# Pairs of rows summed at planned places all over an iteration of the mixture, its prologue too; expert loops unrolled; block loads and stores one per expert

## The chip, the cores and the metric

The kernel runs on one core of a Trainium2 chip. The metric is the device time of one execution in microseconds (us), as the median of three runs. Times from the trace come from one further execution, which was profiled; its time stands below beside that of the runs.

## The reference, cut to what matters

```python
def reference(x, src, dst, ...):
    x = x + gnn0(_layernorm(x), src, dst, ...)   # (A)
    x = x + ffn0(_layernorm(x)[None], ...)[0]    # (B)
    x = x + gnn1(_layernorm(x), src, dst, ...)   # (C)
    return x + ffn1(_layernorm(x)[None], ...)[0] # (D)

# gnn0: x is 6250 x 256, 200000 edges
agg = jax.ops.segment_sum(x[src_of_edge], dst_of_edge, num_segments=6250)
out = (agg + x) @ W1 @ W2 + b12
# ffn0, for each of 8 experts e, with w = softmax(mean(x) @ Wr + br) per token
h = relu(bn1(x @ W1[e]));  h = relu(bn2(h @ W2[e]));  y += w[e] * (h @ Wo[e] + bo[e])
# gnn1 starts with the projections of the normalized rows, and is an attention over the edges
```

The change lies in (A), (B) and the projections of (C). The sums over neighbours in (A) are what this text calls the pairs; the eight experts of (B) are what it calls the mixture.

## The kernel before, in words

The 6250 rows are 49 blocks of 128 nodes, in an order sorted by degree (`block_order`). The mixture takes seven blocks at a time: `mixture` has a prologue and seven iterations, i = 0 to 4 as a hardware loop (`Fori`), i = 5 and i = 6 written out.

**Pairs.** The neighbour sums are 1620 gathers. GpSimd (POOL) fetches for each 128 rows of the normalized x by index from `xn_dram`, three bf16 parts of 256 columns (`gather_rows`, L958), into a ring of 15 buffers. Two gathers make a pair. For a pair VectorE (DVE) makes two masks, three pairs ahead (`make_masks`, L989); TensorE (PE) multiplies mask and rows, six matmuls of 256 columns, into one of two PSUM banks `mix_near_ps` (`sum_rows`, L974); DVE adds both halves to the accumulator `first_acc` in SBUF, at a block number that it holds in a register (`Meetings.add_rows`, L1020). Every five pairs DVE loads ten such block numbers with one register load (`Meetings.load`, L1016). PE may not begin a pair before DVE has added the pair two before it, since there are two banks, and POOL may not refill a ring buffer before PE has read it. Engines execute their instructions in the order written, so the order of the code sets where a pair is taken, and it must be the same order on PE and on DVE.

**Where pairs are taken.** The first 300 gathers (150 pairs) are summed in `first_neighbours`, ahead of the mixture and with little else beside them. The other 1320 are taken inside `mixture`, one pair behind each product step of an expert: 15 steps per expert (`HOOKS`: 4 of the second layer, 4 of the next expert's first layer, 7 output sums), in iterations i = 0 to 4 for all eight experts, in i = 5 ten per expert for experts 0 to 5 (`LAST_HOOKS`), in i = 6 none. No pair is taken in the prologue, nor in the parts of an iteration that belong to no expert.

**An iteration.** Experts 0 to 5 first; on PE, DVE, ScalarE (ACT) and the DMA-issuing SP they are an inner hardware loop of three turns with two experts each (`experts_of`). The rest of this text calls what comes behind them the tail: the transposes and product `gin` of the next seven blocks, expert 6, the bias transposes and products, the second layer of expert 7, the transposes and gate logits of the next seven blocks, expert 7's sums, the first layer of the next iteration's expert 0, and the projections (transposes and products with `w_proj`). On DVE the gate's softmax (`gate_softmax`, L1722 to L1724) stands near the end of the tail, and `take_a` behind it.

**SP's queue.** At an iteration's start SP waits until ACT has moved the input on (`x_moved`), issues the seven loads of `mix_x_next` (L1228), waits for the projected rows of the iteration before (`rows_ready`), issues their 14 stores (L1264, L1265), and only then the next weights (L1249), each of which waits for the split of the weights that it overwrites. The block numbers come from one register load of seven registers per group (`blocks_of`, L1216). After expert 5 SP loads the accumulated sums of the next blocks (`load_h`, L1240), which needs a certain number of pairs to have been added; in i = 5 it needs all of them.

In the names below `mix_wide` is the PSUM of the two layers, `mix_turn` that of the transposes, `mix_sums` that of output sums and projections, `mix_h_high` and `mix_h_low` the two parts that ACT and DVE split an activation into.

## Time and profile before

| what | value |
|---|---|
| median of 3 runs | 6013.11 us (6006.69 to 6016.11) |
| the profiled execution's own time | 6019.24 us |
| its span | 6017.4 us |
| mean granted TensorE clock | 0.769 |
| PE busy | 4120.8 us (68%) |
| weight loads of PE (PEld) busy | 3337.1 us (55%) |
| DVE busy | 3867.5 us (64%) |
| POOL busy | 3564.5 us (59%) |
| ACT busy | 2006.7 us (33%) |
| row gathers `near_rows` on POOL | 1620, 978 ns each; 803.7 us idle before them, 404.7 of it on PE |

Busy is the time in which an engine executes; the engines work beside one another, so the shares do not add up. The span is that of the whole program; the prologue and the seven iterations of the mixture take up about 2280 us of it. The clock is a share of 2.4 GHz. Where an instruction was idle before it started, the trace gives the idle time in square brackets with what ended it; "issue" there is time for which the profile shows no wait.

### The profile page before, as it was taken

How to read it: one execution, taken by the hardware profiler on the slowest of the kernel's cores; microseconds unless marked ns; L12 is line 12 of the kernel's file. 1: busy time of each engine (PE TensorE's matmuls, PEld its weight loads, DVE VectorE, ACT ScalarE, POOL GpSimd, SP SyncE). 2: the span in 40 equal slices, each digit the busy share in tenths (PEclk: the TensorE clock that was granted, in tenths of full speed). 3: DMA queues.
4: the chain of work that ended last, by engine and by line, in shares of the span. 5: the costliest groups of instructions: out<-in, count | busy, mean ns of one | idle time of the engine just before them, and what ended most of it. 6: DMA issues, size and time to landing. Idle time of an engine off the chain costs nothing. (4 is left out here: it accounts for less than half of the span.)

```text
span 6017.4 us, 100793 instructions
## 1 busy us (share of the span) xinstructions
PE 4120.8 (68%) x20273; PEld 3337.1 (55%) x20274; DVE 3867.5 (64%) x12148; ACT 2006.7 (33%) x5887; POOL 3564.5 (59%) x3478
## 2 busy tenths in 40 slices
PE   0115656777777777787885777777777777763776
PEld 0112225656656665666674666666666666652665
DVE  8994445756657575775545666666666666645676
ACT  2210003333332333324453444444444444433221
POOL 0205774757667575775104777777777777744444
PEclk8555557989889888989896677777777777756888
DMA  2104554645555465555215666666666666691000
GB/s 72 46 18 117 158 157 132 181 146 176 157 167 174 149 181 150 172 170 153 66 45 151 156 157 157 158 156 157 157 155 160 158 157 158 157 100 61 13 12 18
DMA packets 547563, 780.03 MB, mean 130 GB/s; under 512 B 198308, under 2 KB 414731, under 8 KB 547143
## 3 DMA queue, kind: packets, MB, share of 16 engines
q0 software_dynamic: 184064, 544.81, 33.7%
q1 hardware_dynamic: 363204, 232.08, 15.7%
q8 instruction: 88, 1.44, 0.1%
q14 instruction: 207, 1.70, 0.1%
HBM read 731.35 MB, written 38.76 MB: 128 GB/s over the span
## 5 line engine op out<-in xcount | busy, mean ns | idle before, releaser
L958 POOL DMA_INDIRECT near_rows<-xn_dram,first_nodes x1620 | 1583.6, 978 | 803.7 <-PE mix_near_ps L974 404.7
L1943 POOL DMA_INDIRECT att_gathered<-rows_dram,att_cols x1664 | 1629.3, 979 | 586.7 <-issue 394.0
L2052 PE MATMUL att_sums_ps<-att_gathered,att_is_dst 128*128 128x260 f32 x3328 | 1295.4, 527 | 350.4 <-ACT att_gathered L2024 310.4
L2052 PEld LDWEIGHTS att_sums_ps<-att_gathered,att_is_dst 128*128 128x128 f32 x3328 | 771.6, 256 | 485.6 <-DVE att_is_dst L1971 343.0
L2024 ACT ACTIVATE att_gathered<-att_gathered 128x64 f32<-128x64 f32 x3328 | 872.1, 332 | 0.0
L2041 PEld LDWEIGHTS att_node_ps<-keep_node,att_to_edge 128*128 128x128 f32 x3328 | 665.6, 250 | 342.6 <-issue 254.7
L974 PE MATMUL mix_near_ps<-near_rows,near_is_src 128*128 128x256 bf16 x3960 | 600.0, 292 | 318.6 <-DVE first_acc L1020 306.9
L1020 DVE TENSOR_TENSOR first_acc<-mix_near_ps,first_acc 128x256 f32 x1320 | 556.5, 422 | 311.6 <-issue 175.1
L2041 PE MATMUL att_node_ps<-keep_node,att_to_edge 128*128 x3328 | 551.0, 275 | 221.6 <-DVE att_to_edge L1967 221.6
L974 PEld LDWEIGHTS mix_near_ps<-near_rows,near_is_src 128*128 128x128 bf16 x3960 | 358.9, 103 | 522.8 <-issue 451.9
L1522 ACT ACTIVATE mix_hidden<-mix_wide,w_bn 128x448 f32<-128x448 f32 x448 | 324.4, 724 | 941.9 <-PE mix_wide L1367 938.5
L2017 ACT ACTIVATE att_gathered<-att_scores 128x8 f32<-128x8 f32 x832 | 173.5, 209 | 1248.0 <-DVE att_scores L1988 1245.5
L1655 DVE TENSOR_TENSOR mix_h_low<-mix_hidden,mix_h_high 128x448 fp32r<-128x448 f32 x448 | 279.0, 623 | 223.3 <-ACT mix_h_high L1527 222.4
L2004 DVE TENSOR_TENSOR keep_acc<-att_sums_ps,keep_acc 128x260 f32 x832 | 350.8, 422 | 95.7 <-PE att_sums_ps L2052 95.4
L1980 DVE TENSOR_TENSOR att_terms<-att_node_ps,att_gathered 128x16 f32<-128x16 f32 x832 | 141.1, 170 | 388.1 <-DMA att_gathered<-rows_dram,att_cols 373.0
L1962 DVE TENSOR_SCALAR att_dst_in<-att_cols,keep_block_base 128x2 f32<-128x2 int32 x832 | 193.6, 233 | 298.2 <-issue 285.4
L989 DVE TENSOR_SCALAR near_is_src<-keep_lane,first_local 128x128 bf16<-128x128 bf16 x1620 | 342.7, 263 | 13.5 <-issue 10.0
L1971 DVE TENSOR_TENSOR att_is_dst<-keep_lane,att_dst_in 128x256 f32<-128x256 f32 x832 | 345.1, 415 | 0.0
L1995 DVE TENSOR_TENSOR att_gathered<-att_gathered 128x256 f32<-128x256 f32 x832 | 344.6, 414 | 0.0
L1967 DVE TENSOR_SCALAR att_to_edge<-att_rows,keep_node_id 128x256 f32<-128x256 int32 x832 | 331.2, 398 | 15.8 <-DMA att_rows<-dst_list 11.6
L974 PE MATMUL near_sums_ps<-near_rows,near_is_src 128*128 128x256 bf16 x900 | 227.9, 394 | 144.1 <-DMA near_rows<-xn_dram,first_nodes 82.9
L423 PE MATMUL prep_turn_ps<-keep_ident,prep_keys 128*128 128x128 f32 x286 | 65.2, 416 | 343.4 <-DVE prep_keys L582 324.4
(323 smaller groups left out, 7423.1 us busy)
## 6 DMA issues: line engine op xcount, KB each, us to landing
att_rows<-dst_list SPq DMA_DIRECT2D x832, 128.0 KB
mix_weights<-in_L_ffn_W SPq DMA_DIRECT2D x112, 256.0 KB
att_gathered<-rows_dram,att_cols POOLq DMA_INDIRECT x1664, 3.3
near_rows<-xn_dram,first_nodes POOLq DMA_INDIRECT x1620
mix_weights<-in_L_ffn_Wo SPq DMA_DIRECT2D x56, 256.0 KB
att_cols<-pair_list SPq DMA_DIRECT2D x832, 2.0 KB
xn_dram<-prep_parts SPq DMA_DIRECT2D x7, 1344.0 KB
rows_dram<-mix_rows SPq DMA_DIRECT2D x49, 132.0 KB
```

Source lines behind the costliest of these rows:

```text
L958: pool.indirect_dma_start(out=near.rows[:, t % RING, :], out_offset=None, in_=keep.xn_dram[:, :], in_offset=bass.IndirectOffsetOnAxis(ap=k ...
L974: last = pe.matmul(sums_ps[at // 2 % 2][:, d * D:(d + 1) * D], near.is_src[:, at % NEAR_MASKS, :], near.rows[:, at % RING, n * D:(n + 1) * ...
L989: dve.tensor_scalar(near.is_src[:, at % NEAR_MASKS, :], keep.lane16[:, :], keep.local[:, at_column(k)], None, ALU.is_equal).then_inc(near. ...
L1020: dve.tensor_tensor(here, self.sums_ps[at // 2 % 2][:, d * D:(d + 1) * D].rearrange("p (b d) -> p b d", b=1), here, ALU.add).then_inc(near ...
L1943: pool.indirect_dma_start(out=gathered[:, u, g, :], out_offset=None, in_=keep.rows_dram[:, :], in_offset=bass.IndirectOffsetOnAxis(ap=cols ...
L1967: dve.tensor_scalar(to_edge[:, m, :, :], rows[:, m, :].rearrange("p (q g) -> p g q", g=G), keep.node_id[:, blocks[u]], None, ALU.is_equal) ...
L1971: dve.tensor_tensor(is_dst[:, m, :, :], spread(keep.lane[:, :].rearrange("p (g n) -> p g n", g=1), every), spread(dst_in[:, u, :].rearrang ...
L1995: dve.tensor_tensor(row, row, spread(gathered[:, at, 0, D:ROW].rearrange("p (h o) -> p h o", o=1), [P, HEADS, DO]), ALU.mult).then_inc(lot ...
L2004: dve.tensor_tensor(here, sums_ps[u % TILES][:, 0:ROW].rearrange("p (b d) -> p b d", b=1), here, ALU.add).then_inc(added, 1)
L2024: last = act.activation(row, row, ACT.Copy, scale=gathered[:, at, 1, D + h:D + h + 1])
L2041: last = pe.matmul(node_ps[u % TILES][:, g * 2 * HEADS:(g + 1) * 2 * HEADS], to_edge[:, u % MASKS, g, :], keep.node[:, blocks[u], :].rearr ...
L2052: last = pe.matmul(sums_ps[u % TILES][:, 0:ROW], is_dst[:, u % MASKS, g, :], gathered[:, u % ASLOTS, g, 0:ROW], start=(g == 0), stop=(g == ...
```

## The change

The number of gathers stays 1620, 300 of them ahead of the mixture as before. A planner, `Plan`, gives each place in an iteration a weight (`WORK`) and spreads the pairs over the places in proportion. There are now 30 pairs in the prologue, 120 in each of i = 0 to 4 (as before), 30 in i = 5 (60 before), none in i = 6. In i = 0 to 4 this makes 69 pairs in experts 0 to 5 (90 before; 11 or 12 to an expert) and 51 in the tail (30 before): 7 in `gin`, 11 in expert 6, 5 in the biases, 3 in expert 7's second layer, 5 in the gate's transposes and logits, 4 in expert 7's sums, 4 in the first layer, 12 in the projections. In i = 5 each of experts 0 to 5 has five.

The inner hardware loop over experts 0 to 5 is unrolled on PE, DVE and ACT, and the columns of gate and batch norm that depend on the expert are constants there; SP keeps it. SP's order at an iteration's start becomes: wait for `x_moved` and `rows_ready`, then expert by expert the next weights and one block's load of `mix_x_next` and its two stores (`move_block`), each with a register load of one register; the seventh block behind expert 5, directly ahead of `load_h`. The seven loads in the prologue and the last 14 stores also take one register load per block.

```diff
-HOOKS = 15
-FIRST = 300
-LAST_HOOKS = 10
+ALONE = 300
+FIRST_HOOKS = 30
+HOOKS = 120
+LAST_HOOKS = 30
...
+WORK = {"layer": 14, "sum": 10, "turn": 12, "gin": 9, "bias_turn": 10, "bias": 7, "logits": 15, "project": 19}
...
+        total, at = sum(WORK[kind] for kind, _ in spots), 0
+        self.hooks, self.upto = hooks, {}
+        for kind, name in spots:
+            at += WORK[kind]
+            self.upto[name] = hooks * at // total
...
+    def upto(self, *spot):
+        until = self.plan.upto.get(spot, self.done)
+        for h in range(self.done, until):
+            self.emit(self.unit, h)
+        self.done = max(self.done, until)
...
                     if not last:
                         sp.wait_ge(x_moved, i + 1)
                         sp.sem_inc(pause, 1)
-                        load_x(i + 1)
                     if not first:
-                        store_rows(i - 1)
-
-                    def body(j):
+                        sp.wait_ge(rows_ready, i * 2 * SB)
+                        sp.sem_inc(pause, 1)
+
+                    def move_block(b):
+                        if not last:
+                            load_x(i + 1, b, block_at((i + 1) * SB + b))
+                        if not first:
+                            store_rows(b, block_at((i - 1) * SB + b))
+
+                    with sp.Fori(0, X0 // 2 - 1) as j:
                         for e in range(2):
                             load_next_weights(i * X0 + j * 2 + e, j * 2 + e + 1, j * 2 + e + 2)
-                    experts_of(sp, i, body)
+                            move_block(j * 2 + e)
+                    move_block(SB - 1)
...
                 def super_block(i, last=False):
-                    def body(j):
-                        for e in range(2):
-                            q, unit = i * X0 + j * 2 + e, unit_of(i, j, e)
-                            layer(q, 1, unit, 0)
-                            layer(q + 1, 0, unit, 4)
-                            sums_of_expert(q, i * S + j * SB, C_E + e * SB, unit, 8)
-                    experts_of(pe, i, body)
+                    hooks = Hooks(*unit_of(i), sum_pairs)
+                    for u in range(X0 - 2):
+                        q = i * X0 + u
+                        layer(q, 1, hooks, u)
+                        layer(q + 1, 0, hooks, u)
+                        sums_of_expert(q, i * S, C_E + u * SB, hooks, u)
...
+                    hooks.upto("gin_turn", 3)
                     for b in range(SB):
                         add_sum(x_next[:, b, :], half, c + b, b % 2)
+                        hooks.upto("gin", b)
...
                     if not last:
                         gate_shifted(i + 1, i * T, T_R1)
-                        split_h1((i + 1) * X0, unit, 11)
+                        split_h1((i + 1) * X0, hooks, 7)
                         gate_softmax(i + 1)
+                        hooks.upto("project", SB - 1)
                     take_a(i)
```

The next rows are PE's order at the end of the projections in the loop's iterations, of the kernel before (`mix_turn` transposes the normalized rows, `mix_sums` takes the projections).

```order
L1333 MATMUL mix_turn<-keep_ident,mix_rows 128x128 x2
L1328 REGISTER_ALU
L1333 MATMUL mix_turn<-keep_ident,mix_rows 128x128 x2
L1338 REGISTER_ALU
L1340 MATMUL mix_sums<-w_proj,mix_at 128x264 x2
L1340 MATMUL mix_sums<-w_proj,mix_at 128x260 x2
L1338 REGISTER_ALU
L1340 MATMUL mix_sums<-w_proj,mix_at 128x264 x2
```

The products follow the transposes with nothing between. The same place of the kernel after:

```order
L1385 MATMUL mix_turn<-keep_ident,mix_rows 128x128 x2
L1380 REGISTER_ALU
L1385 MATMUL mix_turn<-keep_ident,mix_rows 128x128 x2
L1020 REGISTER_ALU
L1026 MATMUL mix_near_ps<-near_rows,near_is_src 128x256 x3
L1020 REGISTER_ALU
L1026 MATMUL mix_near_ps<-near_rows,near_is_src 128x256 x3
L1391 REGISTER_ALU
L1393 MATMUL mix_sums<-w_proj,mix_at 128x264 x2
L1393 MATMUL mix_sums<-w_proj,mix_at 128x260 x2
L1020 REGISTER_ALU
```

PE now takes pairs there: three among and behind the transposes, of which the last stands directly ahead of the products, and nine behind the products of the blocks.

DVE's order at the end of the gate's softmax in the loop's iterations, before:

```order
L1723 RECIPROCAL mix_top<-mix_top 128x7
L1606 REGISTER_ALU
L1724 TENSOR_TENSOR mix_gate<-mix_gate,mix_top 128x56
L1739 ISA
L1740 TENSOR_REDUCE mix_a_new<-mix_rows 128x4
```

`take_a` (L1739, L1740) follows the softmax at once. And after:

```order
L1779 RECIPROCAL mix_top<-mix_top 128x7
L1660 REGISTER_ALU
L1780 TENSOR_TENSOR mix_gate<-mix_gate,mix_top 128x56
L1041 ISA
L1041 TENSOR_SCALAR near_is_src<-keep_lane,first_local 128x128
L1041 ISA
L1041 TENSOR_SCALAR near_is_src<-keep_lane,first_local 128x128
L1072 ISA
L1072 TENSOR_TENSOR first_acc<-mix_near_ps,first_acc 128x256
```

All twelve pairs that PE takes in the projections follow on DVE in one piece behind the last operation of the gate's softmax, ahead of `take_a`, which was next in line before.

SP's order where an iteration's expert loop begins, before (the last of seven loads of `mix_x_next`, then the stores):

```order
L1228 DMA mix_x_next<-in_x 128x256
L1261 ISA
L1216 ISA
L1216 TENSOR_LOAD first_block_order
L1217 ISA
L1264 ISA
L1264 DMA rows_dram<-mix_rows 128x264
L1265 ISA
L1265 DMA residual_dram<-mix_residual 128x256
L1264 ISA
```

The stores stand between the loads and the weights. And after, from the head of SP's loop over experts (its weights, then one block):

```order
L1292 ISA
L1292 DMA mix_weights<-in_L_ffn_W 128x2x256
L1289 REGISTER_ALU
L1292 ISA
L1292 DMA mix_weights<-in_L_ffn_W 128x2x256
L1292 DMA mix_weights<-in_L_ffn_Wo 128x2x256
L1270 ISA
L1270 TENSOR_LOAD first_block_order
L1271 ISA
L1264 REGISTER_ALU
L1264 DMA mix_x_next<-in_x 128x256
L1270 ISA
```

The weights' issues now stand ahead of the stores, and the loads and stores of a block come one block per expert, each with its own register load.

## Rows read from the trace of the kernel before

**Rows 1.** Busy time by stretch: five iterations, experts and tail of one, sixth, its tail.

```profile
core 0: us, PE busy (x) PEld busy (x) DVE busy (x) ACT busy (x) POOL busy (x), PEclk, DMA share, GB/s
960.40:2724.30 1763.90, 1363.58 (x8075) 1092.47 (x8075) 1153.67 (x3512) 571.64 (x955) 1179.38 (x1200) 0.89 0.56 165
1308.00:1542.10 234.10, 175.20 (x1080) 140.25 (x1081) 154.46 (x468) 72.60 (x115) 167.02 (x171) 0.89 0.61 181
1542.10:1663.60 121.50, 96.37 (x538) 77.30 (x536) 75.68 (x234) 41.06 (x75) 68.69 (x70) 0.89 0.46 134
2724.30:3003.40 279.10, 221.68 (x1258) 181.97 (x1256) 165.54 (x457) 113.11 (x190) 105.30 (x105) 0.91 0.40 114
2908.00:3003.40 95.40, 78.27 (x358) 65.98 (x356) 42.80 (x107) 40.28 (x74) 0.00 (x0) 0.82 0.11 36
```

**Rows 2.** Timeline of POOL, start, length, [idle before]; then POOL’s waits in 1345 to 1515 us.

```profile
1349.10 0.95 POOL L958 DMA_INDIRECT near_rows<-xn_dram,first_nodes  x1 [0.30 <-issue]
1350.35 0.95 POOL L958 DMA_INDIRECT near_rows<-xn_dram,first_nodes  x1 [0.30 <-issue]
...
POOL near_rows L958 <- PE mix_near_ps L974: 11.3, 37, 0.3
```

**Rows 3.** Timeline of SP’s queue: layer-one weight loads, fifth and sixth iterations’ experts.

```profile
2789.44 10.87 SPq L1249 DMA_DIRECT2D mix_weights<-in_L_ffn_W  x2
2817.86 10.88 SPq L1249 DMA_DIRECT2D mix_weights<-in_L_ffn_W  x2
...
3045.23 10.33 SPq L1249 DMA_DIRECT2D mix_weights<-in_L_ffn_W  x2
3065.37 10.40 SPq L1249 DMA_DIRECT2D mix_weights<-in_L_ffn_W  x2
```

**Rows 4.** Timeline of PE: first product of an iteration, and the sixth iteration’s turn-over.

```profile
1663.59 0.47 PE L1367 MATMUL mix_wide<-mix_h_high,mix_weights_high 128*128 128x448 f32 x1 [2.94 <-issue]
...
2912.78 3.44 PE L1333 MATMUL mix_turn<-keep_ident,mix_residual 128*128 128x128 f32 x14 [4.59 <-DMA mix_residual<-first_acc]
```

**Rows 5.** Timeline of DVE: one register load’s stall, and one pair between two other operations.

```profile
1570.27 0.99 DVE L1020 TENSOR_TENSOR first_acc<-mix_near_ps,first_acc 128x256 f32 x2 [2.44 <-issue]
...
1573.47 0.41 DVE L989 TENSOR_SCALAR near_is_src<-keep_lane,first_local 128x128 bf16<-128x128 bf16 x2
1573.79 0.98 DVE L1020 TENSOR_TENSOR first_acc<-mix_near_ps,first_acc 128x256 f32 x2
1574.69 0.70 DVE L1655 TENSOR_TENSOR mix_weights_low<-mix_weights,mix_weights_high 128x512 fp32r<-128x512 f32 x1
```

**Rows 6.** Timeline at the start of two iterations: SP’s queue, ACT and PE behind it.

```profile
1312.28 3.54 SPq L1228 DMA_DIRECT2D mix_x_next<-in_x  x7
1317.45 0.35 SPq L1264 DMA_DIRECT2D rows_dram<-mix_rows  x1
...
1326.15 1.18 SPq L1249 DMA_DIRECT2D mix_weights<-in_L_ffn_W  x2
...
1332.20 0.62 ACT L1492 CAST mix_weights_high<-mix_weights 128x512 fp32r<-128x512 f32 x1 [11.90 <-DMA mix_weights<-in_L_ffn_W]
...
3018.60 0.74 PE L1367 MATMUL mix_wide<-mix_xt_high,mix_weights_high 128*128 128x448 f32 x1 [5.98 <-ACT mix_hidden L1522]
```

**Rows 7.** Timeline of the prologue: SP’s loads, PE’s first and last steps.

```profile
912.89 4.03 SPq L1228 DMA_DIRECT2D mix_x_next<-in_x  x7
918.31 4.45 SPq L1240 DMA_DIRECT2D mix_residual<-first_acc  x7
...
924.33 1.97 PE L1333 MATMUL mix_turn<-keep_ident,mix_residual 128*128 128x128 f32 x8 [32.48 <-DMA mix_residual<-first_acc]
...
960.37 0.46 PE L1367 MATMUL mix_wide<-mix_h_high,mix_weights_high 128*128 128x448 f32 x1
```

**Rows 8.** Timeline of an iteration’s end: projections on PE, the gate on DVE.

```profile
1291.44 1.93 PE L1340 MATMUL mix_sums<-w_proj,mix_at 128*128 128x264 f32 x8
...
1294.69 0.22 DVE L1724 TENSOR_TENSOR mix_gate<-mix_gate,mix_top 128x56 f32<-128x56 f32 x1
```

More of the change, by code:

```diff
@@ L928, in landings, with __init__, expert_spots, gin_spots @@
         return (self.turn + rest // RING) * 16 + 16
-NO_UNIT = Unit(INC, None, 0, 0)
+WORK = {"layer": 14, "sum": 10, "turn": 12, "gin": 9, "bias_turn": 10, "bias": 7, "logits": 15, "project": 19}
+class Plan:
+    def __init__(self, spots, hooks):
+        total, at = sum(WORK[kind] for kind, _ in spots), 0
[3 more added lines that the diff above has]
+            self.upto[name] = hooks * at // total
+def expert_spots(u):
+    spots = [("layer", (name, u, t)) for name in ("second", "first") for t in range(4)]
+    return spots + [("sum", ("sum", u, b)) for b in range(7)]
+def gin_spots():
+    return [("turn", ("gin_turn", j)) for j in range(4)] + [("gin", ("gin", b)) for b in range(7)]
+def gate_spots():
+    return [("turn", ("gate_turn", j)) for j in range(4)] + [("logits", ("logits", n)) for n in range(2)]
+def first_spots():
+    return [("layer", ("first", 7, t)) for t in range(4)]
+NO_PLAN = Plan([], 0)
+FIRST_PLAN = Plan(gin_spots() + gate_spots() + first_spots(), FIRST_HOOKS)
+PLAN = Plan(sum((expert_spots(u) for u in range(6)), []) + gin_spots() + expert_spots(6)
+            + [("bias_turn", ("bias_turn", n)) for n in range(2)] + [("bias", ("bias", b)) for b in range(7)]
+            + [("layer", ("second", 7, t)) for t in range(4)] + gate_spots() + [("sum", ("sum", 7, b)) for b in range(7)] + first_spots()
+            + [("turn", ("project_turn", j)) for j in range(4)] + [("project", ("project", b)) for b in range(7)], HOOKS)
+LAST_PLAN = Plan(sum((expert_spots(u) for u in range(6)), []), LAST_HOOKS)
+class Hooks:
+    def __init__(self, unit, plan, emit):
+        self.unit, self.plan, self.emit, self.done = unit, plan, emit, 0
+    def upto(self, *spot):
[3 more added lines that the diff above has]
+        self.done = max(self.done, until)
 def at_column(k):
@@ L1040, in _ @@
             def _(pool):
-                gather_rows(pool, keep, near, 0, FIRST + RING)
+                gather_rows(pool, keep, near, 0, ALONE + RING)
             @block.scalar
@@ L1049, in _ @@
                 pieces = dict(fold_tensor(pe))
-                for n, unit in enumerate(units):
-                    for h in range(HOOKS):
-                        sum_rows(pe, near, sums_ps, unit, h)
-                        piece = pieces.get(n * HOOKS + h)
-                        if piece:
-                            piece()
+                for h in range(unit.hooks):
+                    sum_rows(pe, near, sums_ps, unit, h)
+                    piece = pieces.get(h)
+                    if piece:
+                        piece()
             @block.vector
@@ L1061, in _ @@
                 for h in range(LEAD):
-                    make_masks(dve, keep, near, units[0], h)
-                for n, unit in enumerate(units):
-                    for h in range(HOOKS):
-                        make_masks(dve, keep, near, unit, h + LEAD)
-                        meetings.add_rows(unit, h)
-                        piece = pieces.get(n * HOOKS + h)
-                        if piece:
-                            piece()
-                dve.wait_ge(near.added, FIRST)
+                    make_masks(dve, keep, near, unit, h)
+                for h in range(unit.hooks):
+                    make_masks(dve, keep, near, unit, h + LEAD)
+                    meetings.add_rows(unit, h)
+                    piece = pieces.get(h)
+                    if piece:
+                        piece()
+                dve.wait_ge(near.added, ALONE)
 T_H, T_X, T_R = 0, 4, 8
@@ L1290, in super_block @@
                     store_x(i)
-                load_x(0)
+                for b in range(SB):
+                    load_x(0, b, block_at(b))
                 load_h(0)
@@ L1302, in _ @@
                 super_block(NSB - 1, last=True)
-                store_rows(NSB - 1)
+                sp.wait_ge(rows_ready, NSB * 2 * SB)
+                for b in range(SB):
+                    store_rows(b, block_at((NSB - 1) * SB + b))
                 sp.wait_ge(rows_out, STORES * (NSB + 1))
@@ L1390, in layer, with sums_of_expert @@
                                     lambda r, k: source[r][:, k, part * HALF:(part + 1) * HALF]).then_inc(wide_full, 1)
-                            if hook + t < unit.hooks:
-                                sum_rows(pe, near, near_ps, unit, hook + t)
-                def sums_of_expert(q, half, c, unit, hook):
+                            hooks.upto("second" if n else "first", u, t)
+                def sums_of_expert(q, half, c, hooks, u):
                     pe.wait_ge(weights_low[2], q + 1)
```

203 lines of the change are left out of this document (100 added, 103 removed).

## The prediction, made before the changed kernel was timed

> **What bounds the kernel now.** I read the busy time by stretch first, since busy shares of the whole span mix stages. The five iterations of the loop take 1763.9 us, 352.8 each; the sixth, with half the pairs, takes 279.1 [rows 1]. One iteration falls apart in two: 234.1 us for experts 0 to 5, with 171 gathers, and 121.5 us for the tail, with 70.
>
> In the experts the reader should look at POOL. A gather starts every 1.25 us, 0.95 of work and 0.30 of "issue", and the waits on PE are at most 0.3 us each, 11.3 us in all in a stretch of 170 [rows 2]. Over the loop a gather's mean is 1179.38 / 1200 = 0.98 us [rows 1], so 1.28 with the issue time. The 90 pairs of six experts need 180 x 1.28 = 230 us of the 234.1: POOL is the bound there. In the tail its 70 gathers need 90 us of 121.5: it has time left, and PE with DVE sets the pace.
>
> What PE, DVE and ACT would need without POOL is read from the weight loads of the unrolled iterations: from one layer-one load to the next 2817.86 - 2789.44 = 28.4 us with 10 pairs, and 3065.37 - 3045.23 = 20.1 us with none [rows 3]. A pair beside an expert costs 0.83 us.
>
> So time is lost because pairs lie thick where POOL is short and thin where it isn't. The ideal of 240 gathers at 1.28 us is 308 us an iteration, not 352.8.
>
> **Experts 0 to 5.** They now hold 11.5 pairs each: 20.1 + 11.5 x 0.83 = 29.7 us on PE's side, and 23 x 1.28 = 29.4 us on POOL's. The two are within 0.3 us, so each will wait for the other at times; I take 30.0, or 180 for six. Bounds: 178 (PE alone) and 186 (a gather's time more for each). The experts' own loop jumps go with the unrolling; the pace above is of unrolled code and holds this already, so I cost them at nothing more. Cover for it is POOL before, and none now.
>
> **Weights first.** At an iteration's start SP issues seven loads at 1312.28, stores from 1317.45, and the weights at 1326.15; ACT waits 11.90 us for these [rows 6]. With the weights first they can go out at the latest where the first store did, 8.7 us earlier, which leaves up to 3.2 of the wait. My 180 has no such wait in it; the bound of 186 covers what may be left. The loads and stores that are moved behind lie beside the experts; the next readers are `gin` and `load_h` in the tail.
>
> **The tail.** The sixth iteration's tail has no pairs: 95.4 us, of which PE waited 4.59 for `load_h` [rows 1, 4], so 90.8 of work. The loop's tail takes 121.5 with 30 pairs and 2.94 of jump [rows 4]: (121.5 - 2.9 - 90.8) / 30 = 0.93 us a pair. Now there are 51: 90.8 + 2.9 + 51 x 0.93 = 141. Two waits are added. The first stands in the projections: PE's third pair there needs the bank of the first, which DVE adds only behind the gate's softmax; PE starts its products at 1291.44, DVE ends the softmax at 1294.69 + 0.22 [rows 8]. With two additions (0.98) that makes 3.5 + 1.0, so 4 us, bounds 0 and 9: behind it on DVE stand 12 pairs in one piece, about 12 x 1.22 = 15 us [rows 5] beside 13 us of PE's own work and its pairs, and the next iteration's additions wait for them. The second: `load_h` stands behind the last block's loads and stores, and in the sixth iteration PE waited 4.59 us for it, so bounds 0 and 4.6; I take 2. Tail: 147.
>
> An iteration is 180 + 147 = 327 us, 25.8 less than 352.8; five give **-129**.
>
> **The sixth and seventh.** Five pairs to an expert: 6 x (20.1 + 5 x 0.83) = 146, well under way of POOL (10 x 1.28 = 13 us of 24). Its tail has no pairs still: 95.4, and 4.6 for the same `load_h` wait again behind more stores: 246 for 279.1, **-33**. In the seventh PE waits 5.98 us for weights at its start [rows 6], which I take as gone but for one: **-5**.
>
> **The prologue.** PE works from 924.33 to 960.37, 36 us, and takes no pairs [rows 7]. Thirty are added: 30 x 0.93 = 28 on PE's side. On POOL's, the ring of 15 is full when the first pair is taken, so 45 of 60 gathers remain, 45 x 1.28 = 58 us behind 928, until 986. Both say **+28**. Seven loads have seven register loads now for one; the gap between SP's transfers that holds a load of seven registers is 918.31 - 916.92 = 1.39 us [rows 7]. Six more cost between 0 and 8.3; I take 3, since a load of one should be nearer to a seventh of it than to all. The last stores get the same, 3: **+6** in all. The Trainium skill ("Runtime: NRT & Kernel Launch", Instruction fetch mechanics) says that a register load costs about 200 ns per register, in bulk too; seven at once would be 1.4 us, as the gap has it, and single ones no dearer, so by the rule the sum would be 6 us lower.
>
> **Sum.** -129 - 33 - 5 + 28 + 6 = -133. Against the profiled execution's 6019.2 that is 5886, and against the runs' median, 6.1 us lower, 5880. I say 5885.
>
> **Rivals.**
> 1. *POOL alone is the bound* (5790 us). If the spread is so even that POOL never waits, an iteration is 308: 5 x (308 - 352.8) = -224, and -4 for the other terms, so 5791. For it: POOL's gathers are back to back in the experts already [rows 2]. Against: pairs in the tail have cost 0.93 us on top of it, not nothing.
> 2. *The tail's pairs are dear* (5961). A pair on DVE alone is two masks and two additions, 1574.69 - 1573.47 = 1.22 us [rows 5]. If each of the 51 costs that, the tail is 90.8 + 2.9 + 62 + 6 = 162, an iteration 342: -54, and -4. For it: DVE takes pairs in lumps, while PE can be only two ahead. Against: 0.93 was measured with 30 in lumps of one.
> 3. *The clock pays* (5824). Against 0.82 in the tail without pairs, 0.89 was granted in that with 30 [rows 1]. PE's work in the tail at 0.89: 78.27 x 0.82 / 0.89 = 72.1 without pairs, so 0.81 us a pair, and 113 with 51. At full clock this would be 12.4 less, five times 62 us less than my sum. Against: 0.91 in the sixth iteration as a whole, which has half the pairs [rows 1]. The Trainium skill ("TensorE: Matmul & The Clock Gate", What's actually happening) says that the default is the throttled state and that activity releases it; by that rule the denser tail gains; the two tails agree with it (0.82 and 0.89), the sixth iteration does not.
> 4. *Slower: DVE's whole time is exposed* (6086). A register load for five pairs stalls DVE for 2.44 us [rows 5], 0.49 a pair; with 1.22 that is 1.71. If PE stands at the second bank through each lump, the tail is 90.8 + 2.9 + 51 x 1.71 + 6 = 187 and an iteration 367: +71, and -4. It decides from a price of 1.45 us a pair, where an iteration is 353.6 again. For it: no ACT or PE work of the tail can pass the lump of 12. Against: beside an expert the same four operations and loads cost 0.83.
>
> **How the numbers follow.** The forecast has 0.46, rival 1 0.17, rival 2 0.15, rival 3 0.10, rival 4 0.09; a price of 1.4 to 1.5 us, where gain and loss cancel, gets 0.03. A measurement tells about 0.2% from no change, 12 us. Faster by more: 0.46 + 0.17 + 0.15 + 0.10 = 0.88; slower 0.09; same 0.03. The range takes in rivals 1 to 3 and their uncertainty of some 14 us: 5775 to 5975. It leaves out 0.12.
>
> **What would show it.** Right: first products of the second layer 327 us apart in the loop, about 30 us to an expert with no wait of ten us for weights in the first one, a tail of 147, a prologue of 64 to 67 us on PE in which POOL is busy, and POOL's waits on PE no longer gathered in the tail. Rival 1 shows as 308 with POOL back to back throughout; rival 2 and 4 as PE's pairs waiting on DVE's additions in the tail; rival 3 as a granted clock near 1 there. The forecast is wrong if the experts still stand at 37 us, or if the last pairs of the projections hold up the next iteration's first expert by more than the 9 us allowed.

## The result, and the profile after

The changed kernel takes 5861.29 us (5857.2 to 5862.14), the kernel before on the same chip 6011.81: a ratio of 0.9749, interval 0.9732 to 0.9766, or 150.5 us less. Forecast were 5885 and a range of 5775 to 5975. The profiled execution has a span of 5860.3 us, 157.1 less than before, at a clock of 0.768 (0.769 before).

First the busy time by stretch, cut as in [rows 1]: the prologue from PE's first transpose, the five iterations of the loop, experts 0 to 5 and the tail of the second of them, the sixth iteration and its tail.

```profile
924.30:993.60 69.30, 50.44 (x288) 40.14 (x289) 44.88 (x152) 12.62 (x23) 50.19 (x52) 0.78 0.56 161
993.60:2599.30 1605.70, 1310.75 (x8078) 1072.31 (x8076) 1150.97 (x3514) 572.16 (x955) 1185.97 (x1204) 0.92 0.62 182
1316.10:1496.40 180.30, 146.67 (x955) 121.46 (x955) 134.59 (x394) 72.52 (x115) 135.77 (x137) 0.97 0.66 198
1496.40:1638.60 142.20, 115.67 (x661) 93.21 (x661) 95.43 (x310) 42.06 (x76) 101.76 (x106) 0.85 0.57 163
2599.30:2843.30 244.00, 201.19 (x1079) 171.26 (x1076) 135.73 (x343) 109.24 (x189) 53.68 (x51) 0.87 0.30 87
2752.70:2843.30 90.60, 77.75 (x356) 65.04 (x356) 40.46 (x105) 40.19 (x74) 0.00 (x0) 0.83 0.09 28
```

The loop's 1763.9 us [rows 1] are now 1605.7, an iteration 321.1; the experts 180.3 for 234.1, the tail 142.2 for 121.5, the sixth iteration 244.0 for 279.1. POOL's work for the loop's 1200 gathers is what it was (1179.38 us [rows 1] and 1185.97): it waits less. The waits in the four iterations that follow the first, kernel before and kernel after:

```profile
POOL near_rows L958 <- PE mix_near_ps L974: 263.7, 265, 21.1
PE mix_near_ps L974 <- DVE first_acc L1020: 226.6, 175, 6.1
PE mix_wide L1367 <- ACT mix_hidden L1522: 52.9, 8, 10.5
```

```profile
POOL near_rows L1010 <- PE mix_near_ps L1026: 116.9, 235, 3.6
PE mix_near_ps L1026 <- DVE first_acc L1072: 137.8, 110, 5.1
PE mix_sums L1422 <- DVE mix_x_now L1789: 54.2, 35, 2.6
PE mix_wide L1422 <- ACT mix_hidden L1579: 5.0, 4, 1.3
DVE first_acc L1072 <- issue: 88.5, 53, 3.2
```

POOL's longest wait falls from 21.1 to 3.6 us. The 52.9 us that PE lost on the first layers were the weights; they are 5.0. What is left for PE is mostly DVE: pairs not yet added, and sums not yet taken (and `load_h`, below).

The weights at an iteration's start, on SP and on ACT, answer to [rows 6]:

```profile
1318.48 4.90 SPq L1292 DMA_DIRECT2D mix_weights<-in_L_ffn_W  x2
...
1326.08 0.62 ACT L1549 CAST mix_weights_high<-mix_weights 128x512 fp32r<-128x512 f32 x1 [0.44 <-DMA mix_weights<-in_L_ffn_W]
```

They go out 2.4 us behind the iteration's first product, and ACT waits 0.44 us for 11.90. The price stands at the end of the experts. PE's timeline: the first product after the prologue, the first of the second iteration, and the transposes of the next seven blocks in the second and the sixth.

```profile
993.62 0.45 PE L1422 MATMUL mix_wide<-mix_h_high,mix_weights_high 128*128 128x448 f32 x1
1316.06 0.46 PE L1422 MATMUL mix_wide<-mix_h_high,mix_weights_high 128*128 128x448 f32 x1 [2.80 <-issue]
...
1496.38 1.97 PE L1385 MATMUL mix_turn<-keep_ident,mix_residual 128*128 128x128 f32 x8 [6.22 <-DMA mix_residual<-first_acc]
...
2752.73 3.44 PE L1385 MATMUL mix_turn<-keep_ident,mix_residual 128*128 128x128 f32 x14 [8.88 <-DMA mix_residual<-first_acc]
```

In the loop PE waits 6.22, 4.47, 4.85 and 4.94 us for `load_h`, where before it did not wait in these four; in the sixth it is 8.88 for 4.59 [rows 4].

In the projections of the second iteration, DVE's softmax and its first pair behind it, and PE's third pair and its products, answer to [rows 8]:

```profile
1611.28 0.21 DVE L1778 TENSOR_REDUCE mix_top<-mix_gate 128x7 f32<-128x56 f32 x1 [3.95 <-ACT mix_gate L1565]
1611.76 0.22 DVE L1780 TENSOR_TENSOR mix_gate<-mix_gate,mix_top 128x56 f32<-128x56 f32 x1
1612.24 0.42 DVE L1041 TENSOR_SCALAR near_is_src<-keep_lane,first_local 128x128 bf16<-128x128 bf16 x2 [0.26 <-DVE mix_gate L1780]
...
1613.74 1.44 PE L1026 MATMUL mix_near_ps<-near_rows,near_is_src 128*128 128x256 bf16 x6 [5.10 <-DVE first_acc L1072]
1614.98 2.94 PE L1393 MATMUL mix_sums<-w_proj,mix_at 128*128 128x264 f32 x8
1618.40 1.93 PE L1393 MATMUL mix_sums<-w_proj,mix_at 128*128 128x264 f32 x8
```

The wait is there, 5.10 us, and behind it a pair takes 1.44 us and the first eight products 2.94, where they take 1.93 a little later. The granted clock (third figure from the end in the next line) is 0.61 in the 4.2 us behind the wait, so mostly the lower of its two levels; it is 0.99 in the 5.1 us of the wait itself and 1.00 from 1617.9 to 1624.0:

```profile
1613.70:1617.90 4.20, 4.16 (x16) 3.21 (x17) 2.48 (x10) 0.38 (x1) 1.90 (x2) 0.61 0.24 77
```

SP's loads in the prologue and its first and last store at the end, answering to [rows 7]:

```profile
911.89 5.93 SPq L1264 DMA_DIRECT2D mix_x_next<-in_x  x7
919.24 4.51 SPq L1283 DMA_DIRECT2D mix_residual<-first_acc  x7
...
3026.66 0.35 SPq L1306 DMA_DIRECT2D rows_dram<-mix_rows  x1
...
3035.79 0.45 SPq L1307 DMA_DIRECT2D residual_dram<-mix_residual  x1
```

### The profile page after: what moved, and what is told of

It is laid out like the page before. It is cut to its first block and busy times, and to the rows that moved or that the text cites. A ratio compares the mean times of both kernels' runs of the same rounds, so it can differ in the third digit from the quotient of the medians.

```text
span 5860.3 us, 100372 instructions
## 1 busy us (share of the span) xinstructions
PE 4100.5 (70%) x20273; PEld 3347.6 (57%) x20274; DVE 3854.7 (66%) x12148; ACT 2005.0 (34%) x5887; POOL 3575.3 (61%) x3478
## 5 line engine op out<-in xcount | busy, mean ns | idle before, releaser
L2111 PE MATMUL att_sums_ps<-att_gathered,att_is_dst 128*128 128x260 f32 x3328 | 1324.7, 538 | 333.2 <-ACT att_gathered L2083 311.2
L2111 PEld LDWEIGHTS att_sums_ps<-att_gathered,att_is_dst 128*128 128x128 f32 x3328 | 787.7, 261 | 471.6 <-DVE att_is_dst L2030 322.6
L1422 PE MATMUL mix_sums<-mix_weights_high,mix_h_high 128*128 128x256 f32 x784 | 261.1, 333 | 106.8 <-DVE mix_x_now L1789 106.2
L2026 DVE TENSOR_SCALAR att_to_edge<-att_rows,keep_node_id 128x256 f32<-128x256 int32 x832 | 318.2, 382 | 16.7 <-DMA att_rows<-dst_list 12.6
```

The source lines that it names most:

```text
L2111: last = pe.matmul(sums_ps[u % TILES][:, 0:ROW], is_dst[:, u % MASKS, g, :], gathered[:, u % ASLOTS, g, 0:ROW], start=(g == 0), stop=(g == ...
```

## The experiments

Theory: the gain comes from the places of the pairs and from the weights, each where its wait was. Rival: one of the two, or the unrolling, is all of it; and beside that, that some of the new places cost more than they give. Each kernel was timed beside the kernel before on its own chip, so ratios are compared. Iterations are read from PE's first second-layer products, experts and tail are parted at the first transpose of the next seven blocks, as above (a wait for `load_h` counts to the experts); all in us, means over the five iterations of the loop.

| kernel | ratio | iteration | experts 0 to 5 | tail | sixth |
|---|---|---|---|---|---|
| before | 1 | 352.8 | 231.1 | 121.7 | 279.0 |
| the change | 0.9749 (0.9732 to 0.9766) | 321.1 | 180.2 | 140.9 | 243.9 |
| e1_old_places | 0.9910 (0.9894 to 0.9927) | 342.3 | 221.6 | 120.6 | 270.8 |
| e2_stores_first | 0.9815 (0.9799 to 0.9832) | 329.5 | 187.1 | 142.3 | 253.5 |
| e3_no_project | 0.9791 (0.9774 to 0.9807) | 328.8 | 192.5 | 136.3 | 240.1 |
| e4_blocks_early | 0.9713 (0.9697 to 0.9730) | 318.5 | 177.2 | 141.4 | 239.3 |
| e5_before_weights_first | 0.9918 (0.9901 to 0.9934) | 346.2 | 224.5 | 121.8 | 267.9 |
| e6b_ten_an_expert | 0.9840 (0.9824 to 0.9857) | 333.4 | 184.9 | 148.5 | 240.7 |
| e7_turn_pairs_early | 0.9651 (0.9635 to 0.9667) | 313.2 | 177.8 | 135.4 | 242.8 |
| e8_double_load | 0.9716 (0.9700 to 0.9732) | 319.3 | 177.7 | 141.6 | 243.4 |
| e9_two_at_a_time | 0.9637 (0.9621 to 0.9653) | 309.9 | 174.2 | 135.7 | 239.2 |
| e10_ten_first_steps | 0.9782 (0.9765 to 0.9798) | 326.2 | 180.1 | 146.2 | 239.2 |
| e11_last_pairs_early | 0.9635 (0.9619 to 0.9651) | 312.5 | 177.2 | 135.3 | 226.1 |
| e12_together | 0.9614 (0.9600 to 0.9627) | 311.4 | 174.2 | 137.1 | 228.9 |

**The change with the pairs at their old places.**

```diff
-FIRST_HOOKS = 30
+FIRST_HOOKS = 0
-LAST_HOOKS = 30
+LAST_HOOKS = 60
...
+def even(spots):
+    return [("layer", name) for _, name in spots]
...
+PLAN = Plan(even(sum((expert_spots(u) for u in range(7)), [])
+            + [("layer", ("second", 7, t)) for t in range(4)] + [("sum", ("sum", 7, b)) for b in range(7)] + first_spots()), HOOKS)
+LAST_PLAN = Plan(even(sum((expert_spots(u)[:10] for u in range(6)), [])), LAST_HOOKS)
```

> The changed kernel with the pairs at their old places (one behind each of the 120 product steps of an iteration, none in the prologue, 60 in the sixth iteration); unrolled experts and SP's new order stay. Theory A, the places bring the gain: the experts stay bound by POOL (90 pairs, 180 x 1.28 = 230 us of 234), so an iteration stays at 348 to 352 us; only the waits for weights in the sixth and seventh (about 12 and 5 us) and 0 to 4 us an iteration are gained: about 5980 us. Rival B, SP's order and the unrolling bring most of it: iterations of 335 or less, at most 5930 us.

54 us less than before: more than theory A's 31 or so, far less than rival B's 80. An iteration is 342.3, lower than the 348 to 352 expected, since the weights' wait was not all covered by POOL.

**SP's queue alone, on the kernel before.**

```diff
-                        load_x(i + 1)
                     if not first:
-                        store_rows(i - 1)
+                        sp.wait_ge(rows_ready, i * 2 * SB)
...
+                            move_block(j * 2 + e)
+                    move_block(SB - 1)
```

> The kernel before, with the change's SP queue alone (weights first, one block's load and two stores per expert, loops kept). Theory A: the change with the pairs at their old places gave 54 us, and SP's order is all of that: the first expert falls from 46 to about 36 us, iterations to 342 to 345, the sixth and seventh gain 13: 45 to 55 us less, ratio 0.991 to 0.9925. Rival B: the unrolling gave most of it (three jumps of some 3 us an iteration on PE and DVE): only 10 to 25 us less here, ratio 0.996 to 0.998.

0.9918 beside 0.9910: theory A. The queue alone gives 49 us, the unrolling on top of it 5, which the two intervals do not tell from nothing; nor do they exclude more, and the two traces have iterations of 346.2 and 342.3. The first experts fall from about 46 to 36 us, and the sixth iteration from 279.0 to 267.9. So the rest of the change, some 97 us of 151, is the places (by the next run, which takes the queue away from the change, places and unrolling together are 111).

**The change without the new queue.**

```diff
-                            load_x(i + 1, b, block_at((i + 1) * SB + b))
-                            store_rows(b, block_at((i - 1) * SB + b))
...
+                        for b, at in enumerate(blocks_of(i + 1)):
+                            load_x(i + 1, b, at)
...
+                        for b, at in enumerate(blocks_of(i - 1)):
+                            store_rows(b, at)
```

> The changed kernel with SP's old order at an iteration's start: seven loads, fourteen stores, then the weights (register loads of seven again). Theory A: the wait for weights in the first expert comes back (some 9 to 12 us an iteration), and the wait of PE for load_h, 4.5 to 6.2 us in the loop and 8.9 in the sixth, goes: 5 x (10 - 5) + (11 - 5) + 5, so 5880 to 5900 us. Rival B: POOL fetches on while PE waits and the experts are as near to its bound as to PE's, so the wait is caught up: 5850 to 5866 us.

0.9815 for 0.9749, 40 us more: above theory A's 19 to 39 by a little, and far from rival B. SP's queue, ACT's cast and PE's first-layer product of the third iteration's first expert:

```profile
1651.13 4.17 SPq L1264 DMA_DIRECT2D mix_x_next<-in_x  x7
...
1657.46 0.36 SPq L1306 DMA_DIRECT2D rows_dram<-mix_rows  x1
...
1666.55 1.16 SPq L1292 DMA_DIRECT2D mix_weights<-in_L_ffn_W  x2
...
1672.67 0.62 ACT L1545 CAST mix_weights_high<-mix_weights 128x512 fp32r<-128x512 f32 x1 [14.06 <-DMA mix_weights<-in_L_ffn_W]
...
1673.97 0.74 PE L1418 MATMUL mix_wide<-mix_xt_high,mix_weights_high 128*128 128x448 f32 x1 [11.52 <-ACT mix_hidden L1575]
```

In the loop that expert takes 43 to 46 us for 31 to 33 in the change, and PE's wait for `load_h` is gone: 12 lost and 5 won (in the sixth iteration it stays, 8.83 us). With the old places the queue gave 49 us, here 40: POOL, working on, made good at most a part of the wait in either.

**No pairs in the projections.**

```diff
-            + [("turn", ("project_turn", j)) for j in range(4)] + [("project", ("project", b)) for b in range(7)], HOOKS)
+, HOOKS)
```

> The changed kernel with no pairs in the projections; the twelve go to the other places in the same proportions. Theory A: the wait of 5.1 us of PE's third pair for DVE behind the softmax goes, and twelve pairs cost as much elsewhere: 0 to 5 us less an iteration, 5836 to 5861 us. Rival B: pairs in the projections are the cheap ones, since DVE has nothing else there, and in the experts POOL is at its bound (13 pairs each are 33 us for 29): an iteration of 325 to 335, 5875 to 5920 us.

25 us more, as rival B had it. Experts and tail of the second iteration, with 76 and 44 pairs:

```profile
1321.30:1513.20 191.90, 154.93 (x997) 127.91 (x997) 139.62 (x416) 72.91 (x115) 142.51 (x144) 0.95 0.66 192
1513.20:1648.90 135.70, 111.20 (x619) 87.81 (x620) 90.28 (x288) 41.49 (x75) 93.38 (x97) 0.85 0.56 160
```

The experts rise by 12.3 us for 7.4 pairs more (of 1714 units of weight an expert now has 182: 120 x 6 x 182 / 1714 = 76.4), 1.7 us a pair, and the tail falls by 4.6: 0.6 a pair, although the wait of 5 us went with the pairs. In spite of that wait, a place in the projections is the cheaper one.

**Blocks moved early.**

```diff
-                    with sp.Fori(0, X0 // 2 - 1) as j:
-                        for e in range(2):
-                            load_next_weights(i * X0 + j * 2 + e, j * 2 + e + 1, j * 2 + e + 2)
-                            move_block(j * 2 + e)
-                    move_block(SB - 1)
+                    for u in range(X0 - 2):
+                        load_next_weights(i * X0 + u, u + 1, u + 2)
+                        for b in range(2 * u, min(2 * u + 2, SB)):
+                            move_block(b)
```

> The changed kernel with SP's loop over experts written out and two blocks moved in each of experts 0 to 2, the seventh in expert 3, so that load_h follows no stores closely. Theory A: the wait of PE for load_h (6.2, 4.5, 4.9, 4.9 us in four iterations, 8.9 in the sixth) goes and nothing takes its place: 25 to 34 us less, 5827 to 5836 us. Rival B: POOL's bound is 308 us of the 321 now, so POOL, which works on while PE waits for load_h, gives part of it back: 5 to 15 us less, 5846 to 5856 us, with more waits of PE for rows or of POOL less.

0.0036 less, 22 us, between the two theories; the intervals stand just apart (0.9730 and 0.9732), and the iterations are 318.5 for 321.1. PE's transposes in the second iteration and in the sixth:

```profile
1488.32 1.04 PE L1384 MATMUL mix_turn<-keep_ident,mix_residual 128*128 128x128 f32 x8
...
2736.47 3.28 PE L1384 MATMUL mix_turn<-keep_ident,mix_residual 128*128 128x128 f32 x14 [8.84 <-DMA mix_residual<-first_acc]
```

The loop's wait was for the stores and is gone: 4.1 us in the mean of five (20.5 / 5), of which the experts keep 3.0 and the iteration 2.6, so a part is given back, as rival B has it. It takes the new places too: with the pairs at their old places, and with the queue alone, the loop's transposes wait 0 to 0.5 us behind the same stores. The sixth's wait was not for the stores.

**DVE takes the transposes' pairs ahead of the softmax** (on top of blocks moved early).

```diff
                         split_h1((i + 1) * X0, hooks, 7)
+                        hooks.upto("project_turn", 3)
                         gate_softmax(i + 1)
```

> The changed kernel with blocks moved early, and DVE taking the three pairs of the projections' transposes ahead of the gate's softmax instead of behind it. Theory A: PE's wait of 5.1 us there goes and nothing takes its place: 20 to 25 us less than with blocks moved early alone (ratio 0.9713), 0.967 to 0.968. Rival B: what PE gains is waited for on POOL or DVE a few products later (POOL's 308 us of 318 an iteration): 0 to 10 us less, 0.9697 to 0.9713.

0.0062 or 37 us less than with blocks moved early alone; more than theory A's 20 to 25; by the iterations 5 x 5.3 = 27. PE at the same place of the second iteration:

```profile
1595.65 0.82 PE L1384 MATMUL mix_turn<-keep_ident,mix_rows 128*128 128x128 f32 x6
1596.31 0.82 PE L1026 MATMUL mix_near_ps<-near_rows,near_is_src 128*128 128x256 bf16 x6
1596.96 1.93 PE L1392 MATMUL mix_sums<-w_proj,mix_at 128*128 128x264 f32 x8
```

The third pair waits for nothing, and pair and products run at once at 0.82 and 1.93 for 1.44 and 2.94. The tail falls by 6.0 us, the wait and 0.9 more.

**Ten pairs to an expert, spread, and at the first ten steps** (both on top of the last kernel: with a fourth pair among the projections' transposes PE would else wait for DVE behind the softmax, which waits for ACT, which waits for those transposes). `merged` puts two plans one behind the other.

```diff
-PLAN = Plan(sum((expert_spots(u) for u in range(6)), []) + gin_spots() + expert_spots(6)
+EXPERT_HOOKS = 60
+PLAN = merged(Plan(sum((expert_spots(u) for u in range(6)), []), EXPERT_HOOKS), Plan(gin_spots() + expert_spots(6)
...
-            + [("turn", ("project_turn", j)) for j in range(4)] + [("project", ("project", b)) for b in range(7)], HOOKS)
+            + [("turn", ("project_turn", j)) for j in range(4)] + [("project", ("project", b)) for b in range(7)], HOOKS - EXPERT_HOOKS))
```

> The changed kernel with blocks moved early and with DVE taking the pairs of the projections' transposes ahead of the softmax, and with 10 pairs to each of experts 0 to 5 (60 in all for 69), 60 in the tail for 51. Theory A: beside the experts POOL is still the dearer bound (in the run without pairs in the projections 7.4 pairs more cost 11.9 us there and saved 6 in the tail), so 9 pairs fewer there give 9 to 14 us and cost 7 in the tail: 2 to 7 us less an iteration than the same kernel with 69, 10 to 35 us in all. Rival B: with 11.5 pairs an expert is as short as PE makes it (0.83 a pair on either side): no difference, within 8 us.

Both wrong, and by far: 0.9840 for 0.9651, 114 us more. The tail's nine pairs cost 13 us, more than the 0.93 of before, and the experts are *longer* with fewer pairs, 184.9 for 177.8. DVE between an expert's last layer step and its first sum, and PE's waits in four iterations:

```profile
1400.49 0.43 DVE L1050 TENSOR_SCALAR near_is_src<-keep_lane,first_local 128x128 bf16<-128x128 bf16 x2
1403.57 0.99 DVE L1081 TENSOR_TENSOR first_acc<-mix_near_ps,first_acc 128x256 f32 x2 [2.64 <-issue]
...
1405.07 0.87 DVE L1797 SCALAR_TENSOR_TENSOR mix_x_now<-mix_sums,mix_gate,mix_x_now 128x256 f32<-128x256 f32 x2
```

```profile
PE mix_sums L1430 <- DVE mix_x_now L1797: 114.7, 27, 5.9
```

Ten pairs are two register loads of ten numbers, so in every expert one falls at the same step, the last one ahead of its sums; PE, which has two banks for sums, stands for up to 5.9 us (2.6 in the change, where 11.5 pairs let the loads wander). So I tried the same ten at the first ten steps, where the second load falls two steps earlier:

```diff
-PLAN = merged(Plan(sum((expert_spots(u) for u in range(6)), []), EXPERT_HOOKS), Plan(gin_spots() + expert_spots(6)
+PLAN = merged(Plan([("layer", name) for u in range(6) for _, name in expert_spots(u)[:10]], EXPERT_HOOKS), Plan(gin_spots() + expert_spots(6)
```

> The kernel with ten pairs to each of experts 0 to 5, these now at the first ten steps (eight layer steps, two sums, as before in the sixth iteration) and not spread over the fifteen; the tail stays at 60 pairs. Theory A: with ten spread pairs the second register load of an expert always fell just ahead of its sums (30.5 us an expert); with these steps it falls on the sixth layer step: 28.4 us an expert as before in the sixth iteration, 12 us less an iteration, ratio 0.973 to 0.976 for 0.984. Rival B: ten pairs an expert leave POOL's fetches out of step and PE waits for DVE's additions wherever the loads stand: 30 us or more an expert, 0.982 to 0.986.

Between the two. The same wait is 28.1 us with 1.0 at most, and an iteration 7 us shorter:

```profile
PE mix_sums L1430 <- DVE mix_x_now L1797: 28.1, 47, 1.0
PE mix_near_ps L1035 <- DVE first_acc L1081: 197.7, 150, 3.5
```

But PE now waits for additions of pairs, and the tail of 60 pairs stays at 146.2. So the place of the load is worth some 35 us of the 114 (the ten pairs moved with it, and no run parts the two); the rest is that nine more pairs in the tail cost 1.2 to 1.5 us each, while nine fewer give the experts nothing. The change's 69 to 51 stands between two worse ones (76 to 44, and 60 to 60).

**Register loads.** The run meant to double them says nothing on them:

```diff
         self.dve.load(self.regs[0:n], self.keep.meet_block[:, here])
+        self.dve.load(self.regs[0:n], self.keep.meet_block[:, here])
```

> The changed kernel with blocks moved early and every register load of ten block numbers on DVE done twice: 24 more of about 2.4 us in an iteration, 58 us of DVE's time. Theory A: PE and POOL bound an iteration and DVE has room: 5 to 20 us more an iteration, at most 110 us in all over blocks moved early alone. Rival B: DVE is the bound of the iteration now (230 us of its instructions and 58 of register loads stand in 318, and its waits are between them): 45 to 58 us more an iteration, and some 240 to 300 in all.

The second load into the same registers is not in the built program, which has the same instructions as blocks moved early: 0.9716 beside 0.9713 is how closely a run repeats. In its place the loads were cut up (on top of the transposes' pairs early):

```diff
-BLOCKS_HELD = 10
+BLOCKS_HELD = 2
```

> The kernel with blocks moved early and the transposes' pairs taken early, with two block numbers per register load on DVE, one load ahead of each pair, for ten ahead of every fifth. Theory A: what hurts is the length of the stall (2 to 3 us of DVE at once, while PE can be only two pairs or two sums ahead); five short loads of 0.4 to 0.7 us hide where one long one doesn't: 2 to 8 us less an iteration, 0.958 to 0.9635. Rival B: DVE's whole time counts, and five loads of two cost more than one of ten (120 x 0.6 for 24 x 2.4, so 14 us more an iteration): 0.970 to 0.978.

0.9637 for 0.9651, an edge beside theory A's figure, with overlapping intervals: the times do not part the two kernels. The traces do speak for theory A, 309.9 for 313.2 an iteration, in the experts alone. DVE's register loads and waits in four iterations, with ten numbers and with two at a time (the loads' shortest, median and longest time is in ns):

```profile
L1055 DVEq TENSOR_LOAD <-first_meet_block x94: 1061/1682/3428, 1322.0 to 2536.8; - x94
DVE first_acc L1072 <- issue: 102.3, 61, 3.4
PE mix_near_ps L1026 <- DVE first_acc L1072: 128.9, 114, 3.4
```

```profile
L1055 DVEq TENSOR_LOAD <-first_meet_block x475: 520/532/1257, 1320.1 to 2536.3; - x159
DVE first_acc L1072 <- issue: 59.8, 174, 1.1
PE mix_near_ps L1026 <- DVE first_acc L1072: 90.1, 100, 4.8
PE mix_near_ps L1026 <- DMA near_rows<-xn_dram,first_nodes: 33.0, 44, 2.8
POOL near_rows L1010 <- PE mix_near_ps L1026: 78.6, 258, 0.3
```

Five short loads take longer in sum than one long one, 5 x 0.53 us for 1.68 in the median, as rival B has it; yet DVE's idle time that shows falls from 102.3 to 59.8 us, and PE's waits for additions from 128.9 to 90.1. And now POOL never waits over 0.3 us while PE waits for rows: an iteration of 306 to 315 us is POOL's 308.

**The sixth iteration's pairs in experts 0 to 4** (on top of the transposes' pairs early).

```diff
-LAST_PLAN = Plan(sum((expert_spots(u) for u in range(6)), []), LAST_HOOKS)
+LAST_PLAN = Plan(sum((expert_spots(u) for u in range(5)), []), LAST_HOOKS)
```

> The kernel with blocks moved early and the transposes' pairs taken early, with the sixth iteration's thirty pairs in experts 0 to 4, six to each, and none in expert 5. Theory A: PE's wait of 8.8 us for load_h there is for the last pair's addition; with the pairs done an expert earlier it goes, and the time per pair stays: 5 to 9 us less in the sixth iteration, 234 to 238 us for it. Rival B: load_h waits for its turn in SP's queue behind the weights: the wait stays at over 6 us and the iteration at 240 to 243.

226.1 us for 242.8, twice what theory A gave; the transposes wait for nothing:

```profile
2691.85 1.04 PE L1384 MATMUL mix_turn<-keep_ident,mix_residual 128*128 128x128 f32 x8
```

So that wait was for the last pair's addition. Its 8.8 us are half of the gain; the other experts are no longer, with six pairs for five, the last one is 4.6 us faster without any, and the tail is 3.3 shorter.

**All that helped, together.**

> All that helped in one kernel: blocks moved early, the transposes' pairs early on DVE, block numbers two at a time, the sixth iteration's pairs in experts 0 to 4. Theory A: the parts lie in different places and add: iterations of 306 to 312 us, a sixth of 224 to 228, ratio 0.960 to 0.962. Rival B: with short loads the sixth iteration was no longer behind, or the loop has only POOL's 308 us left, so the parts overlap: 0.9625 to 0.9645.

0.9614 (0.9600 to 0.9627): 5795.14 us where the kernel before takes 6027.12, and below the change's interval. It does not stand clear of the last-pairs run (0.9635) or the short loads' (0.9637), whose intervals overlap its own. On the loop the short loads add little, 311.4 for the last-pairs run's 312.5: the experts fall by 3.0 us (3.6 in the run with short loads alone), and the tail gives 1.8 back. POOL is back to back there too:

```profile
POOL near_rows L1010 <- PE mix_near_ps L1026: 78.6, 258, 0.3
```

## Why the prediction was right

Its sum was -133 against the profiled execution; its terms, against the two traces:

| term | forecast | measured |
|---|---|---|
| five iterations | -129 | 1763.9 to 1605.7: -158.2 |
| sixth | -33 | 279.0 to 243.9: -35.1 |
| seventh, with the last stores | -5 + 3 | -4.1 |
| prologue, with its loads | +28 + 3 | 960.37 to 993.62: +33.3 |
| the stages behind the mixture | 0 | 2813.9 to 2821.0: +7.1 |

The last line is code that the change does not touch; over all profiled runs it was 2813.9 to 2832.7 us long, so it is scatter.

**The forecast's 5885 was 24 us high**, and some of its terms came out only because two errors met. It counted the wait for `load_h` to the tail; cut in that way, and with 20.5 / 5 = 4.1 us of that wait, an iteration is 176.1 and 145.0 us, for a forecast of 180 and 147: 5.9 us over-counted, 29 of the loop's 158.

**Experts.** 176.1 is a little under the bound of 178; the run with blocks moved early, which has no such wait, stands at 177.2. POOL's 138 x 1.28 = 177 is what they come to; PE had 29.7 an expert at the pace of the sixth and seventh iterations. In the stretch of rows above the granted clock was 0.97, where [rows 1] had 0.89: that is faster PE work which the forecast had not put in. The first expert has no wait for weights, as said.

**Tail.** Its average price is (140.9 - 3.1 - 90.8) / 51 = 0.92 us a pair (3.1 is the mean of the jumps), the forecast's 0.93. But that is luck: the average holds the wait of 5.1 us in the projections, which the forecast had added beside the 0.93, as 4. Without it a pair cost 0.82, and 0.81 in the run that takes the wait away. So the price per pair was put 0.11 too high, 5 to 6 us of a tail, and the two waits, 5.1 for 4 and 4.1 for 2, 3 us too low.

**`load_h`.** Put at 2 with a bound of 4.6; it was 4.5 to 6.2 in four of the loop's iterations, 8.9 in the sixth. The step that failed is the reading of its row: the wait in the sixth [rows 4] was for the last pair (the last-pairs run; with the new queue and the old places it stayed at 4.6), that of the loop for the stores (blocks moved early). They are two waits: the first grew from 4.6 to 8.9 since the change puts the last pair behind expert 5's last sum, and only the second is the queue's. The sixth's sum came out all the same, since its 95.4 already held the wait of 4.59 that was added to it again: 9.2 us for a measured 8.9, for another reason.

**Weights.** They have no term of their own in the forecast, which has their wait in the 352.8 and not in the 180; alone on the kernel before they are worth 49 us, and with the new places 40.

**Unrolling.** Costed at nothing; 5 us, not to be told from nothing.

**Prologue and end.** In the prologue SP's next loads start at 919.24 for 918.31 and PE's first transpose at 925.31 for 924.33: one load of seven registers made into seven costs 1.0 us. At the end six loads stand for one of six (the last block's number is a constant), and from ACT's last copy to the last store it is 9.61 for 8.38 us: 1.2. The forecast had 3 for each. The Trainium skill ("Runtime: NRT & Kernel Launch", Instruction fetch mechanics) says some 200 ns per register, in bulk too, by which single loads would cost nothing more; here each further load cost 0.16 and 0.25 us. PE's part of the prologue grew by 32.3 us (36.0 to 68.3) for 28; the same code took 63.9 to 69.0 us in the other runs that have it, so 28 is within its scatter.

**Rivals.** POOL's bound (rival 1) was not reached by the change: 321 for 308, since PE stood for `load_h` and the projections. With these two waits gone and with short register loads it was, at 310. Rival 2 did not hold at 51 pairs; at 60 each of the nine more cost 1.2 us, or 1.5 where the register loads stood badly, which is rival 4's exposed DVE. Rival 3, the clock: in the loop it rose from 0.89 to 0.92, but in the experts (0.97) and not in the tail (0.85 for 0.89), so not for its reason. In the tail PE stands for DVE, and the rows behind such a wait are the slow ones, 2.94 for 1.93 us at a clock of 0.61. What raised the clock in the experts stays open: with the pairs back at their old places it was 0.94 to 0.95 there too, with PE as little busy as before (0.76 to 0.78 of the time), and with the queue alone on the kernel before 0.90 to 0.92. So the places alone do not explain it. The Trainium skill ("TensorE: Matmul & The Clock Gate", What's actually happening) has activity release the throttle; the experts of the change agree, with PE busy 0.81 of the time for 0.75 and a clock of 0.97 for 0.89; its tail, busy 0.81 for 0.79 at a clock of 0.85 for 0.89, does not, nor do the experts with the old places.

## What to carry to other kernels

When background work (here fetched rows) rides beside foreground work, look in each stage for which engine has room, and set its share by the price there, not one per step. The price changes with the share: moving 7.4 pairs from the tail into the experts, where the fetching engine was full, cost 1.7 us each and saved 0.6; moving nine the other way cost 1.2 to 1.5 each and saved nothing. Of a background step's waits the worst are those that stand just ahead of an operation that the bound engine needs at once: taking away those that were left (behind a softmax, behind stores, behind a last addition, behind register loads) gave half as much again as the whole change (0.0135 beside 0.0251). A planner that spreads by weight alone does not see them.

## What was not expected of the hardware

A wait of PE cost more than its length: behind 5.10 us of waiting the granted clock was 0.61 for 4.2 us, a pair took 1.44 us for 0.82 and eight products 2.94 for 1.93, and taking the wait away gave 6.0 us of the tail. A register load of ten numbers took DVE 1.68 us in the median, one of two 0.53: short loads take longer in sum, but in the traces the experts were 3.0 and 3.6 us shorter with them; the times of the whole program do not tell this from nothing. And the experts' granted clock rose from 0.89 to 0.97; it rose to 0.95 even with the pairs at their old places, so not only because PE was no longer held by POOL. What raised it, no run here shows.
